# One stage for normalisation, projection and relative positions, and products of 128 rows in feed-forward and experts

## The edit

The two first functions become one, `norm_qkv_relative`, without loops in the program: eleven turns are written out, and in a turn image i is normalised, image i-1 is projected and image i-2 gets its relative positions. The image comes from HBM already with channels on the partitions (`laid_x`), so the transposes go; the tables of relative positions come already turned and spread. The 512-pixel halves of a query product are written to the two halves of the partitions of one PSUM bank. Queries are stored twice in SBUF: by rows on partitions 0 to 63, by ScalarE, and by columns of the image on partitions 64 to 127, by VectorE. The products for rows use the first half, those for columns the second, 96 query columns each. ScalarE takes out the row terms and the values, VectorE the column terms. GpSimd makes the 32 tables of differences.

In feed-forward, 192 channels become 128 and 64, and the 64 low parts are packed below their high parts: five products instead of six. ScalarE makes three copies of a group instead of two, and one more that doubles the last 64 channels before the transpose.

In the experts, the last product of the first matrix has 128 rows (64 of zeros) instead of 64, from one more copy of ScalarE, and the number of the expert is read at the head of the step. Nothing else of the kernel is changed.

```diff
--- before.py
+++ after.py
+def norm_qkv_relative(nc, hbm):
+
+    n, depth = B, 3
+    QU, KU, VU = 3, 4, TPI
+    UNITS = QU + KU + VU
+    RU = 8
+    AT = IMG // RU
+    WLOADS, SSTEPS = 6, 12
+    R = 2 * IMG - 1
     with cleared_semaphores(nc) as sem, ExitStack() as ctx:
...
+        sb = lambda name, shape, dt=F32: ctx.enter_context(nc.sbuf_tensor(f"n0_{name}", shape, dt))
+        pb = lambda name, shape: ctx.enter_context(nc.psum_tensor(f"n0_{name}", shape, F32))
+        avg = sb("avg", [D2, D2])
+        w = sb("w", [D2 + 1, 2, 3 * D])
+        power = sb("power", [D2, 2])
+        xc, xn = sb("xc", [D2, 2, 2, S]), sb("xn", [D2 + 1, 2, 2, S])
+        stats, mv = sb("stats", [D2, 2, 2, 6]), sb("mv", [D2, 2, 2])
...
+        q = sb("q", [P, 2, 3, S])
+        khi, klo = sb("khi", [D2, 2, 2, S], F32R), sb("klo", [D2, 2, 2, S], F32R)
+        vst = sb("vst", [P, 2, NH // 2, TPI, 2, VW])
+        diag = sb("diag", [P, R, 4])
+        diff = sb("diff", [P, IMG, IMG, 4])
+        rel = [sb(f"rel{a}", [P, 2, 3, S]) for a in "hw"]
+        out = pb("out", [P, 3, 512])
+        relp = pb("relp", [P, 4, 512])
+        gst = pb("gst", [D2, 512])
...
+        def rolled(step):
+            for k in range(n + depth):
+                step(Turn(k, k % 2, n, 2))
...
+                if t.has(0) and t.item(0) > 1:
+                    i = t.item(0)
+                    sp.wait_ge(normed_a, i - 1)
+                    sp.wait_ge(normed_v, i - 1)
+                    sp.dma_start(xc[:, t.slot(0), :, :], hbm["laid_x"][i].rearrange("h c n -> c h n")).then_inc(loaded_x[t.slot(0)], 16)
...
+            def differ(ats):
+                for at in ats:
+                    need(pool, differed, at)
+                    nc.gpsimd.tensor_tensor(diff[64:P, at, :, :], diag[64:P, IMG - 1 - at:2 * IMG - 1 - at, :],
+                                            diag[64:P, 2 * IMG - 2 - at, :].unsqueeze(1).broadcast_to([64, IMG, 4]), ALU.subtract).then_inc(differed, 1)
...
+            def queries(t, us):
+                if not t.has(2):
+                    return
+                i, x = t.item(2), xn[:, t.slot(2), :, :]
+                for u in us:
+                    if u == 0:
+                        pe.wait_ge(normed_a, i + 1)
+                        pe.wait_ge(normed_v, i + 1)
+                    free(i, u)
                     for h in range(2):
-                        for c in range(TPI):
-                            mm = nc.tensor.transpose(xT[:, h, c * P:(c + 1) * P], xi[:, s, c, h * D2:(h + 1) * D2], ident[:, :])
-                    mm.then_inc(xT_ready, 1)
-                if t.has(2):
-                    i, x = t.item(2), xn[t.slot(2)]
-                    pe.wait_ge(normed_a, i + 1)
-                    pe.wait_ge(normed_v, i + 1)
-                    for u in range(6):
-                        g, o = u // 2, 512 * (u % 2)
-                        project(u, i, lambda h, k: w[0:k, h, 64 * g:64 * g + 64], lambda h, k: x[0:k, h, o:o + 512], 64, 512)
-                if t.has(1):
-                    i = t.item(1)
-                    pe.wait_ge(stat_step, SSTEPS * i + 6)
+                        rows = slice(0, D2 + h)
+                        for o in range(2):
+                            mm = nc.tensor.matmul(out[64 * o:64 * o + 64, u % 3, :], w[rows, h, 64 * u:64 * u + 64], x[rows, h, 512 * o:512 * o + 512],
+                                                  start=(h == 0), stop=(h == 1), skip_group_check=True)
+                    mm.then_inc(out_ready, 1)
+
...
+            def relatives(t, us):
+                if not t.has(3):
+                    return
+                i, s = t.item(3), t.slot(3)
+                for u in us:
+                    if u == 0:
+                        pe.wait_ge(q_a, 2 * QU * (i + 1))
+                        pe.wait_ge(q_v, 2 * QU * (i + 1))
+                    if i == 0:
+                        pe.wait_ge(differed, AT * u + AT)
+                    for a in range(2):
+                        need(pe, rel_out[a], RU * i + u - 1)
+                    for k in range(AT):
+                        at = AT * u + k
+                        for a in range(2):
+                            rows = slice(64 * a, 64 * a + 64)
+                            lhs = (diff[rows, at, :, :] if a else diag[rows, IMG - 1 - at:2 * IMG - 1 - at, :]).rearrange("c k j -> c (k j)")
+                            mm = nc.tensor.matmul(relp[:, 2 * a + u % 2, 3 * IMG * k:3 * IMG * k + 3 * IMG], lhs, q[rows, s, :, IMG * at:IMG * at + IMG], start=True, stop=True)
+                            if k == AT - 1:
+                                mm.then_inc(rel_ready[a], 1)
+
+            def step(t):
+                queries(t, range(2))
+                if t.has(1):
+                    pe.wait_ge(stat_step, SSTEPS * t.item(1) + 6)
                     nc.tensor.matmul(gst[:, 0:2], avg[:, :], mv[:, :, 0], start=True, stop=True).then_inc(group_ready, 1)
+                queries(t, range(2, QU))
+                relatives(t, range(0, 2))
+                keys(t, range(0, 2))
+                if t.has(1):
+                    pe.wait_ge(stat_step, SSTEPS * t.item(1) + 10)
                     nc.tensor.matmul(gst[:, 2:4], avg[:, :], spread[:, :], start=True, stop=True).then_inc(group_ready, 1)
+                relatives(t, range(2, 4))
+                keys(t, range(2, KU))
+                relatives(t, range(4, 6))
+                values(t, range(0, 4))
+                relatives(t, range(6, 8))
+                values(t, range(4, VU))
+
+            rolled(step)
+
+        def kept(a, s, u):
+            tile = rel[a][:, s, :, :]
+            view = tile.rearrange("r g (h w) -> r h g w", w=IMG) if a == 0 else tile.rearrange("r g (h w) -> r w g h", w=IMG)
+            return view[:, AT * u:AT * u + AT, :, :], relp[:, 2 * a + u % 2, 0:3 * IMG * AT].rearrange("r (k g n) -> r k g n", k=AT, g=3)
 
...
+                    for u in range(QU):
                         act.wait_ge(out_ready, UNITS * i + u + 1)
-                        nc.scalar.activation(qT[0:4 * HD, g, bass.ds(i * S + o, 512)], out[0:64, u % 3, :], ACT.Copy).then_inc(q_out, 1)
-                    need(act, stored, 64 * (i - 1))
-                    for u in range(6, 10):
-                        g, o = (u - 6) // 2, 512 * (u % 2)
-                        act.wait_ge(out_ready, UNITS * i + u + 1)
-                        nc.scalar.activation(khi[:, s, g, o:o + 512], out[0:D2, u % 3, :], ACT.Copy, scale=QSCALE).then_inc(khi_out, 1)
+                        for o in range(2):
+                            if o:
+                                act.wait_ge(q_v, 2 * QU * i + 2 * u + 1)
+                            nc.scalar.activation(q[0:64, s, u, 512 * o:512 * o + 512], out[64 * o:64 * o + 64, u % 3, :], ACT.Copy).then_inc(q_a, 1)
...
+                    for u in us:
+                        dve.wait_ge(out_ready, UNITS * i + u + 1)
+                        for o in (1, 0):
+                            if not o:
+                                dve.wait_ge(q_a, 2 * QU * i + 2 * u + 1)
+                            nc.vector.tensor_copy(q[64:P, s, u, :].rearrange("c (w h) -> c h w", h=IMG)[:, 16 * o:16 * o + 16, :],
+                                                  out[64 * o:64 * o + 64, u % 3, :].rearrange("c (h w) -> c h w", w=IMG)).then_inc(q_v, 1)
...
-def relative_positions(nc, hbm, qT):
...
@@ -1265,19 +1282,21 @@
         pb = lambda name, shape: ctx.enter_context(nc.psum_tensor(f"ff_{name}", shape, F32))
         sem = lambda name: ctx.enter_context(nc.semaphore(f"ff_{name}"))
         ident, power = sb("ident", [P, P]), sb("power", [P, GT])
-        ln = sb("ln", [D2, 2])
+        ln = sb("ln", [P, 2])
         wo = sb("wo", [D2, 2, D])
-        w1, w3 = sb("w1", [D2, 2, 2, FF], F32R), sb("w3", [D2, 2, 2, FF], F32R)
+        highs, lows, twices = (sb(name, [P, 2, FF], F32R) for name in ("highs", "lows", "twices"))
+        rests = sb("rests", [P, 2, FF], F32R)
         w2, wg = sb("w2", [P, FC, D]), sb("wg", [D2 + 1, 2, E])
         cx, y, t1 = sb("cx", [P, 2, GT, D]), sb("y", [P, 2, GT, D]), sb("t1", [P, 2, GT, D])
-        cT, gT, xT = sb("cT", [D2, 2, 512]), sb("gT", [D2, 2, 2, 512], F32R), sb("xT", [D2 + 1, 2, 512])
-        h, gn, xs = sb("h", [P, GT, D]), sb("gn", [P, GT, D]), sb("xs", [P, 2, GT, D])
+        cT, xT = sb("cT", [D2, 2, 512]), sb("xT", [D2 + 1, 2, 512])
+        gh, gl, gb, gz = (sb(name, [P, 512], F32R) for name in ("gh", "gl", "gb", "gz"))
+        h, gn, xs = sb("h", [P, GT, D]), sb("gn", [P, GT, 2 * P]), sb("xs", [P, 2, GT, D])
         square, ssum, msq, rms = sb("square", [P, D]), sb("ssum", [P, GT]), sb("msq", [P, GT]), sb("rms", [P, GT])
         stats, mv = sb("stats", [P, GT, 6]), sb("mv", [P, GT, 2])
         var, rstd = sb("var", [P, GT]), sb("rstd", [P, GT])
...
                     i = t.item(2)
-                    pe.wait_ge(gn_done, GT * (i + 1))
+                    pe.wait_ge(gn_done, (GT + 1) * (i + 1))
```

(148 more changed lines are left out.)

336 lines of the change are left out of this document (112 added, 224 removed).

## What the kernel has to compute

```python
# x: (8, 32, 32, 192) f32; 12 heads of 16
x = x + L0(_gn(x))                # group norm, 32 groups per image
t = tokens(x)
t = t + L1_attn(_ln_t(t))         # causal attention, rope, feed-forward with 768 hidden
t = t + L1_ffn(_ln_t(t))          # 8 experts, top 1, 469 hidden

def L0(x):                        # attention over an image's 1024 pixels
    q, k, v = split(x @ qkv_w + qkv_b)
    attn = (q * SCALE) @ k.T
    rel_h = einsum('bhwc,hkc->bhwk', q, Rh)   # Rh[h, k] = rel_pos_h[h - k + 31]
    rel_w = einsum('bhwc,wkc->bhwk', q, Rw)
    attn = attn + rel_h[..., :, None] + rel_w[..., None, :]
    return (softmax(attn) @ v) @ proj_w + proj_b

# feed-forward: silu(g @ w1.T) * (g @ w3.T) @ w2.T + h
# expert e of a token: silu(x @ W1[e].T) * (x @ W2[e].T) @ W3[e].T
```

## Where the time went without the edit

| what | value |
|---|---|
| median of three runs | 3930.48 us |
| profiled execution, its own time | 3950.7 us |
| its span | 3949.0 us |
| mean granted TensorE clock | 0.926 |
| TensorE matmul busy (PE) | 3563.2 us, 90% |
| VectorE busy (DVE) | 2341.2 us, 59% |
| ScalarE busy (ACT) | 1878.1 us, 48% |
| GpSimd busy (POOL) | 831.1 us, 21% |
| first issue of the image attention | at 427.69 us |

### Its profile

The page is one execution under the profiler, slowest core; times in us unless marked ns, Lnnn a source line. Parts: engine busy times, 40 slices in busy tenths (PEclk is TensorE's granted clock), DMA queues, the critical chain, the costliest instruction groups (busy, mean ns, idle before and its releaser), DMA issues. The chain is left out here.

```text
span 3949.0 us, 80435 instructions
## 1 busy us (share of the span) xinstructions
PE 3563.2 (90%) x25030; PEld 2352.4 (60%) x25031; DVE 2341.2 (59%) x4814; ACT 1878.1 (48%) x4010; POOL 831.1 (21%) x640
## 2 busy tenths in 40 slices
PE   6979599999999999979969999999879999849994
PEld 3447355555555555547745555555468888737773
DVE  2333487888788888827756778778523333273333
ACT  1212166666666666644425666666523332213331
POOL 2000233223333233213310010000111111043331
PEclk9986699999999999989967999999989999859997
DMA  3434533333333333227732222222221111131114
GB/s 104 135 91 170 142 65 64 57 60 65 64 64 61 56 63 65 40 78 222 223 108 54 66 65 70 69 67 65 61 98 52 52 52 40 35 82 46 46 45 149
DMA packets 222287, 316.75 MB, mean 80 GB/s; under 512 B 41814, under 2 KB 167927, under 8 KB 216824
## 3 DMA queue, kind: packets, MB, share of 16 engines
q1 hardware_dynamic: 199750, 267.38, 27.1%
q0 software_dynamic: 13392, 33.12, 3.2%
q10 hardware_dynamic: 9048, 14.99, 1.4%
HBM read 184.56 MB, written 129.63 MB: 80 GB/s over the span
## 5 line engine op out<-in xcount | busy, mean ns | idle before, releaser
L693 DVE TENSOR_REDUCE a_Mh<-a_ring 128x1 f32<-128x512 f32 x1536 | 960.6, 682 | 245.6 <-PE a_ring L581 245.3
L655 ACT ACTIVATE a_W<-a_sc 128x512 f32<-128x512 f32 x1536 | 793.3, 611 | 490.0 <-PE a_sc L594 489.9
L581 PE MATMUL a_ring<-a_K,a_Qh 63*128 63x512 f32 x1536 | 628.8, 448 | 38.6 <-POOL a_Qh L537 35.1
L960 DVE TENSOR_REDUCE a_Mh<-a_ring 128x1 f32<-128x512 f32 (+3 forms) x1152 | 569.4, 551 | 147.1 <-PE a_ring L847 105.8
L920 ACT ACTIVATE a_W<-a_sc 128x512 f32<-128x512 f32 (+3 forms) x1152 | 509.3, 493 | 304.6 <-PE a_sc L864 287.8
L594 PE MATMUL a_sc<-a_Qh,a_K 64*128 64x512 f32 x1536 | 565.6, 418 | 4.1 <-DMA a_Qh<-a_Mt 1.1
L594 PE MATMUL a_sc<-a_Ql,a_K 64*128 64x512 f32 x1536 | 540.9, 401 | 0.0
L594 PE MATMUL a_sc<-a_Qh,a_E 64*128 64x512 f32 x1536 | 531.3, 395 | 0.0
L842 PE MATMUL a_ring<-a_K,a_A 48*128 48x512 f32 (+3 forms) x1152 | 445.0, 453 | 31.5 <-DMA a_K<-scratch_khi 27.2
L860 PE MATMUL a_sc<-a_A,a_K 49*128 49x512 f32 (+3 forms) x1152 | 414.1, 417 | 0.1
L594 PEld LDWEIGHTS a_sc<-a_Qh,a_K 64*128 64x128 f32 x1536 | 267.5, 186 | 216.6 <-issue 121.9
(11 more groups left out here) (254 smaller groups left out, 5332.5 us busy)
## 6 DMA issues: line engine op xcount, KB each, us to landing
a_X<-scratch_relw SPq DMA_DIRECT2D x96, 256.0 KB, 4.9
a_K<-scratch_khi SPq DMA_DIRECT2D x288, 64.0 KB, 2.5
a_V<-scratch_v SPq DMA_DIRECT2D x96, 136.0 KB, 2.8
scratch_relw<-rp_relw SPq DMA_DIRECT2D x3, 4096.0 KB, 11.7
scratch_relh<-rp_relh SPq DMA_DIRECT2D x3, 4096.0 KB, 11.7
a_X<-scratch_qT SPq DMA_DIRECT2D x96, 128.0 KB, 4.0
a_X<-scratch_relh SPq DMA_DIRECT2D x96, 128.0 KB, 4.0
scratch_ctx<-a_octx POOLq DMA_DIRECT2D x192, 64.0 KB, 2.3
```

What stands on the lines that cost most here:

```text
L581: nc.tensor.matmul(ring[:, b, :], Qh[rows, s, j, c * P:c * P + P], K[rows, s, j, :], start=True, stop=True).then_inc(max_ready, 1)
L655: nc.scalar.activation(W[:, kt % 2, a, j, 512 * h:512 * h + 512], sc[:, u % BANKS, :], ACT.Exp).then_inc(w_ready, 1)
L693: nc.vector.tensor_reduce(Mh[:, t.slot(d), j, c, a:a + 1], ring[:, bank, :], AX.X, ALU.max).then_inc(max_used, 1)
L960: nc.vector.tensor_reduce(Mh[:, t.slot(d), 1 - u % 2, c, o // 512:o // 512 + 1], ring[:, bank, 0:w], AX.X, ALU.max).then_inc(max_used, 1)
```

## Forecast, written ahead of the run

TensorE was taken to bound all three places. From 3930 us, 110 (first stage), 36 (feed-forward) and 38 (experts) were subtracted, about 3746 us; the prediction was 3750 us, with a range of 3685 to 3825.

## On the chip

Change in run time: -6.1%.

The kernel after took 3698.88 us (median of 4 runs, 3691.29 to 3711.74) against 3939.94 us for the kernel before in the same runs: ratio 0.9394, 95% interval 0.9349 to 0.9439, about 241 us faster. The forecast was 3750 us, with 3685 to 3825 as its range.

The account below looks back on a forecast made before the run.

Parts of the forecast that it names:

- the price of the relative products: First stage, relative positions: 64 products of 96 columns, 128 records at 0.12 us, or 15 us per image.
- the turn of 36 us: First stage: one merged turn takes 21.5 us plus 15 us for relative positions, about 36 us; seven full turns 252.
- a bound of 0.18 us: Relative products: upper bound per record, from products 8 columns wide that cost 17.6 us for 96 records.
- half of a full overlap: First stage, query products on two column halves: may overlap in pairs, half of that taken, 2.5 us per image.
- The start: First stage: start and first statistics take 22 us of the stage's 318.
- the last stores: First stage: the last store takes 8 us of the stage's 318.
- idle gaps that would disappear: First stage: idle gaps held the clock down and disappear; relative positions had a granted clock of only 0.66.
- The removed product: Feed-forward: one of six up products goes, 192 in all at 0.246 us, 47 us.
- The third copy of ScalarE: Feed-forward: a third copy of 0.67 us holds back the transposes in each of 16 groups, costing 11 us.
- the 64-row product: Experts: starts 0.31 us after its forerunner, next 0.41 later, where 0.21 is regular; with the return, 0.39 us per block.
- the earlier read of the expert's number: Experts: hides perhaps 0.25 us more per block, and the wait for hidden rows takes back 0.1, over 72 blocks.
- The way to slower: First stage: short relative products at 0.36 us, weights never loading beneath; stage some 590 us, about 4020 us in all.

## Afterwards

### Why the prediction was right, and which steps missed

**The number.** The forecast was 3750 us, within 3685 to 3825. The 3698.88 us measured lie inside that range, 14 us above its lower end. It was the width of the range that held them: the saving of the first stage was forecast 75 us too small, that of feed-forward and experts together 15 us too large.

**The main cause.** The kernel got faster mainly because the first stage ends at 246.0 us instead of 431.0: 185 of the 259 us between the two profiled spans. With the two old stages put back and the rest kept, the kernel took 3885.23 us, against 3698.88 us for the whole change. Of the 185 us, 47 came from row and column products of relative positions working at the same time on the two halves of the array's rows (with all 128 rows for each, the stage ended at 292.7 us), 41 from query products on the two halves of its columns (with one half, 286.8 us), and 26 from the second, column-ordered copy of the queries (with strided reads, 271.7 us). With the query products on one half, the reads strided and the row products ahead of the column products, which undoes their overlap only in part, the stage ended at 328.2 us and still 103 us before the old two. The other 72 us, the remainder if the three add up, are the merging together with the input and the tables that come already laid out, which is work that the launch no longer does. The remainder wasn't run by itself. It fits what the trace of before shows there: 12.5 us of a later start (the projection stage's window begins at 28.0 us, behind a fill of 20.6 us of `qT`, and the first query product of the merged stage stands at 15.5 us); 19 us of preparing tables between the stages; 18.8 us of transposes; and 27 us in which TensorE was idle in the projection stage (237 less 209.9). That is 77 us.

**What bounds the kernel.** The forecast took TensorE as the bound in all three places. It held: in the new first stage TensorE is busy 20.00 of each 20 us from 40 to 220 us, while VectorE has 10 to 15 and ScalarE 9 to 11; in feed-forward it is busy 495 of 537 us, and in the experts 305 of the 320 us from 3320 to 3640.

**First stage, forecast 110 us, measured 185.** The direction and the bound were right, and the size was not. The step that failed is the price of the relative products, and with it the turn of 36 us; a turn took 26.5 us. The forecast took 128 records at 0.12 us, one after another: 15 us per image. A record does take 0.11 us alone on 128 rows, but these have 64 rows and alternate between the two halves of the array, so a pair takes 0.11 us, and an image 8.2 us. That is some 7 us of each of eight images. The 0.12 us lay between a bound of 0.18 us, from records of 8 columns, and one of 0.1 us for which the forecast gave no row. The second step that was short: the query products on two column halves were counted at half of a full overlap, 2.5 us per image; they overlap in full, 10.3 us becoming 5.4. The two make 9.2 of the 9.5 us per turn, and the seven full turns 67 of the 75 us. The start was short as well, with the first query product at 15.5 us where 22 was forecast, and the last stores long, some 11 us after the last relative product instead of 8. The Trainium skill, "TensorE: Matmul & The Clock Gate", Part 3 on packing small matmuls, says that products in distinct row groups run concurrently, and column groups likewise; the traces agree, with 0.11 us for a pair against 0.22 us on all rows, and 0.22 us for a query record against 0.44 us for a key record of as many columns.

**The low clock of the old second stage.** The forecast named its granted clock of 0.66, and put a low clock down to idle gaps that would disappear. In this stage little of the time lay there, and idle gaps don't account for the low clock: it fell again at some 332 and 376 us, with TensorE busy without a gap before. Four windows of the trace of before, strided column records first and contiguous row records behind them, each line with the window, its length, TensorE's busy us, its records in brackets, and the granted clock third from the end:

```profile
290.00:300.00 10.00, 10.00 (x24) 7.09 (x24) 2.65 (x4) 3.12 (x3) 0.00 (x0) 0.50 0.00 0
326.20:330.00 3.80, 3.80 (x10) 1.83 (x9) 0.84 (x2) 1.03 (x1) 0.00 (x0) 1.00 0.53 202
...
316.00:326.00 10.00, 10.00 (x48) 8.79 (x48) 4.15 (x6) 3.46 (x6) 0.00 (x0) 1.00 0.67 270
398.00:403.00 5.00, 5.00 (x13) 3.99 (x12) 1.71 (x2) 0.60 (x1) 0.00 (x0) 0.50 0.55 219
```

Strided records of 256 columns followed each other by 0.43 us at a clock of 0.50 and of 1.00 alike (at 1.00 their weight loads start at 326.61, 327.04 and 327.47), so for them the reads set the pace and not the clock, 1.2 or 2.4 GHz. Contiguous ones did pay for it: 0.21 us at 1.00 and 0.43 at 0.50. But only 38 of those seen ran at the low level, some 8 us of the stage, an estimate; the 192 strided ones at 0.22 us more than the contiguous are some 42. With the strided reads put into the merged stage the clock stayed at 1.00 and the stage still got 25.7 us longer. The Trainium skill, "SBUF — State Buffer", Door 1: The DMA port swizzle, states that each access that crosses to a new 16-byte line of SBUF pays a penalty; a stride of 128 bytes does so each time, and the doubled price here agrees with it.

**Feed-forward, forecast 36 us, measured 25.** The removed product was priced at 47 us. The up products follow each other by 0.23 us before and after, and 192 fewer make 44. The first transposes took some 4 less as well. TensorE's busy time still fell by only 37.5 us, for a reason that the forecast left out: the down products, which the change does not touch, took some 8 us more (768 records at a mean of 354 instead of 340 ns). The granted clock accounts for them. Windows of the kernel after, in the same form:

```profile
2716.00:2721.30 5.30, 2.20 (x16) 1.75 (x17) 2.20 (x3) 4.15 (x8) 0.00 (x0) 0.99 0.01 2
2721.30:2724.50 3.20, 3.20 (x12) 3.20 (x11) 0.00 (x0) 0.59 (x1) 0.00 (x0) 0.50 0.00 0
2724.60:2728.00 3.40, 3.40 (x22) 3.40 (x21) 0.56 (x1) 0.00 (x0) 0.00 (x0) 1.00 0.00 0
```

In the first window TensorE waits amid the transposes and is busy 2.20 of 5.30 us. The down products behind them start at a clock of 0.50, 0.32 us apart, and go on at 1.00, 0.16 us apart. In the kernel before 52 of them stand 0.32 us apart, in the kernel after 105: 53 more at 0.16 us each are 8 us. That the longer waits of the transposes brought the clock down more often is not shown by a run of its own. The third copy of ScalarE was priced at 11 us; the wait of the transposes for the split rows grew from 18.2 to 27.9 us, 9.7 more, and the start of the stage by 3.7 us (36.4 instead of 32.7). So the mechanism was right, and the forecast missed what the low clock costs the products behind the wait.

**Experts, forecast 38 us, measured 34.** In the trace of before, records around the 64-row product stand 0.31, 0.41 and 0.32 us apart, where 0.21 is regular. With zeros in the other half all stand 0.21 apart: some 0.4 us less, as priced, and over 72 blocks 28 to 29 us. For the earlier read of the expert's number, net of new waits, 5 or 6 us are left against 11 forecast. That term was too large: TensorE's idle time over the steady part hardly changed, from 15.8 of 352 us to 15.3 of 320. The two weren't run apart. A block takes 4.45 instead of 4.90 us on average. The Trainium skill, "TensorEngine Tiling (Array Packing)", Key Properties, says that changing the tiling mode drains TensorE; the 0.31 and 0.41 us of the trace of before around that product agree.

**The way to slower** would have been short products at 0.36 us each, with some 590 us for the stage (the forecast's own terms, seven turns of 67 with 67 for the two part turns and 30 for start and store, add up to some 570). They took 0.11 for two.

### What to carry to other kernels

If two sets of products use at most 64 rows each, put their operands on the two halves of the partitions and issue them by turns; count a pair as one. If one set stays at 64 rows amid products of 128, fill it with zeros instead. A low granted clock is not by itself lost time: look first at what one record of each kind costs at either clock, because an operand read with a wide stride may set the pace, and then a second copy in the other order pays.

### What the runs showed of the hardware that was not expected

- A strided record of 256 columns took 0.42 to 0.43 us at a granted clock of 0.50 and of 1.00 alike, while a contiguous one took 0.43 us at 0.50 and 0.21 at 1.00. TensorE was busy 10 of 10 us at a clock of 0.50 there.
- Records of the two row halves did not start in the program's order: with eight row records ahead of the column records, the first column record started after five of them.
- A record of 96 columns on all 128 rows took 0.11 us, where the pace of the contiguous records of 256 columns (0.213 us) would make it 0.08. Records of 8 columns in the feed-forward of before also followed each other by 0.11 us, so fewer columns didn't make these records cheaper.
- The product that follows an idle stretch can be the one that pays: the down products of feed-forward stood 0.32 us apart at a granted clock of 0.50 and 0.16 us apart at 1.00, and 105 instead of 52 of them fell into the low stretches.
